# Moving GpSimd's fills of padding, and its product of gate and bias, in a rotation, attention and MLP block on eight cores

## The chip, the cores and the metric

The kernel runs on the eight NeuronCores of one Trainium2 chip. Each core computes 256 of the 2 x 1024 tokens; four cores share a batch entry, and each of them computes keys and values for all of its 1024 tokens. No core talks to another. The metric is the device time of the slowest core in microseconds (us). A core has five instruction queues that run at the same time and meet in semaphores: TensorE (PE; its weight loads are PEld), VectorE (DVE), ScalarE (ACT), GpSimd (POOL) and SyncE (SP), which here only issues DMAs.

## The reference, cut to what matters

Per token row `x` of 288 features, with one conditioning vector per batch entry:

```python
U, _ = qr(P)                          # P: 288 x 64
R = expm(A(silu(cond) @ W.T + b))     # A: skew-symmetric 64 x 64
z = x @ U
x = x + (z @ R - z) @ U.T
sh1, sc1, g1, sh2, sc2, g2 = split(silu(cond) @ w_mod + b_mod, 6)
q, k, v = heads((ln(x) * (1 + sc1) + sh1) @ w_qkv + b_qkv)   # 16 heads of 18
q, k = ln(q) * g_q, ln(k) * g_k
x = x + g1 * (softmax(q @ k.T * 18 ** -0.5) @ v @ w_proj + b_proj)
x = x + g2 * (gelu((ln(x) * (1 + sc2) + sh2) @ w1 + b1) @ w2 + b2)
```

## The kernel before, in words

The program is written engine by engine, in one block each, and each engine runs its own list in order. What one engine needs of another it waits for on a semaphore (`wait_ge`). So the order of GpSimd's list around the change is simply the order of the lines.

The first half of the time is an elimination. The orthonormal basis of `P` is not formed column by column, but from two 64 x 64 matrices, here called Z and M, that are eliminated in eight blocks (numbered 0 to 7) of eight pivots each. VectorE carries it: for each pivot a reciprocal (`z_rcp`, L1639), a product and a subtraction (`z_blk`, L1658), and the same for M with four slots of lag. ScalarE gives the square roots of the pivots (`inv_root`, L715) and the scaled rows. Between blocks there is a trip over TensorE: VectorE's block goes there (L1092 for M), comes back as rows (`m_rows`, L1732) and updates the rest. At the end of each block VectorE stores the signs of M's pivots (`signs`, L1701, a single operation with two scalars on 64 x 8), and GpSimd corrects the inverse roots in five small operations (`inverse_rows`, L546 to L554, the last of which writes `W_plus`).

Beside the elimination TensorE and ScalarE do other work in fixed slots: the modulation, the matrix exponential, the products of tokens with weights, and the splits of weights into a high and a low half-precision part. The low parts are finished by accumulating DMAs, which GpSimd issues (L492, `add_low`).

When both matrices are done, VectorE writes `W_sb` (L1841) from `W_plus` and `signs`. TensorE turns it (L1358), multiplies it with the exponential and with itself (L1362, L1365) and then rotates the coordinates of all tokens. From there the row statistics follow (`rstd`, L623 on GpSimd), the normalising of queries and keys, their splits into parts in `q_split` and `k_split` (ScalarE L996, which waits for the padding), attention, and the MLP.

The four fills of this change are L597 and L598 (ones and zeros beside the 18 values of each head in `v_op`; in the profile `a_x`, the arena that it lies in) and L601 and L602 (zeros behind the parts in `q_split` and `k_split`, in the arena `a_w`). The product is L606, `gate_bias`, the MLP's gate times its bias; GpSimd itself reads it when it makes `x_gb` (L686) near the end.

Of the kernel before, what the change touches and what calls it, by code (L numbers as in the profile page):

```python
# [15 lines left out]
ALU = mybir.AluOpType  # L16
# [6 lines left out]
NH, HD = 16, 18  # L23
# [11 lines left out]
PARTS = 3  # L35
REM3 = PARTS * REM
BIAS_ROW = REM3
ROWS = 64
# [28 lines left out]
ROW_LOADS = 16 * 6  # L67
# [24 lines left out]
def build(nc, x_own, x_t, cond_t, P, P_t, W_fold, b_fold, w_mod, b_mod_cols, b_mod, w_qkv, b_qkv, g_q, g_k,  # L92
          w_proj, b_proj, w1, b1_cols, w2, b2, out):
    with ExitStack() as ctx:
        def sb(name, shape, dt=F32):
            return ctx.enter_context(nc.sbuf_tensor(name, shape, dt))

        def sem(name):
            return ctx.enter_context(nc.semaphore(name))
# [23 lines left out]
        def cut(arena, at, *shape, dt=F32, rows=P128):  # L123
            n = int(np.prod(shape)) // (1 if dt == F32 else 2)
            view = arena[0:rows, at:at + n]
            if dt != F32:
                view = view.bitcast(dt)
            if len(shape) == 1:
                return view
            names = "abcd"[:len(shape)]  # L130
            return view.rearrange(f"p ({' '.join(names)}) -> p {' '.join(names)}", **dict(zip(names, shape)))
# [26 lines left out]
        v_op = cut(a_x, 0, KT, NH, 32)  # L158
# [6 lines left out]
        q_split = cut(a_w, 2592, QT, NH, ROWS, dt=F16)  # L165
        k_split = cut(a_w, 3616, 2, NH, ROWS, dt=F16)
# [44 lines left out]
        gate = sb("gate", [P128, 2, H])  # L211
        b2_row, gate_bias, bp_row = sb("b2_row", [P128, H]), sb("gate_bias", [P128, H]), sb("bp_row", [P128, H])
# [53 lines left out]
        wf_loaded, fold_loaded, rows_loaded, x_loaded = sem("wf_loaded"), sem("fold_loaded"), sem("rows_loaded"), sem("x_loaded")  # L266
# [8 lines left out]
        xl_ready, sums_kept, z0_psum, z0_kept, pmean_psum = sem("xl_ready"), sem("sums_kept"), sem("z0_psum"), sem("z0_kept"), sem("pmean_psum")  # L275
        ptwo_ready, pc_ready, cols_psum, cols_step, shift_ready = sem("ptwo_ready"), sem("pc_ready"), sem("cols_psum"), sem("cols_step"), sem("shift_ready")
        wsum_ready, wcen_step, cb_psum, cb_kept, wmod_ready = sem("wsum_ready"), sem("wcen_step"), sem("cb_psum"), sem("cb_kept"), sem("wmod_ready")
        wh_ready, wl_ready, pw_psum, pw_kept, pwh_ready = sem("wh_ready"), sem("wl_ready"), sem("pw_psum"), sem("pw_kept"), sem("pwh_ready")
        pwl_ready, pth_ready, ptl_ready, a0_psum, a0_kept = sem("pwl_ready"), sem("pth_ready"), sem("ptl_ready"), sem("a0_psum"), sem("a0_kept")
        gate_psum, gate_kept, gate_ready, angles_psum, angles_kept = sem("gate_psum"), sem("gate_kept"), sem("gate_ready"), sem("angles_psum"), sem("angles_kept")  # L280
# [6 lines left out]
        v_ready, pad_ready, split_step, t_psum, op_ready = sem("v_ready"), sem("pad_ready"), sem("split_step"), sem("t_psum"), sem("op_ready")  # L287
# [8 lines left out]
        wsums_psum, wsums_step, fix_loaded, gate_loaded, cb_loaded = sem("wsums_psum"), sem("wsums_step"), sem("fix_loaded"), sem("gate_loaded"), sem("cb_loaded")  # L296
# [8 lines left out]
        def subs(s):  # L305

            return (BLK - 1) * (s // BLK) + min(s % BLK + 1, BLK - 1)
# [127 lines left out]
        def _(pool):  # L435
# [54 lines left out]
            def add_low(to, src, signal):  # L490

                pool.dma_start(to, src, accum_op=ALU.add).then_inc(signal, 16)  # L492
# [47 lines left out]
            def inverse_rows(b):  # L540

                cols, n = slice(BLK * b, BLK * b + BLK), 5 * b
                diag = z_blk[:, b % Z_SLOTS, :, :].rearrange("p a j -> p (a j)")[:, 0:BLK * (BLK + 2):BLK + 3]
                pool.wait_ge(z_root, BLK * b + BLK)
                pool.wait_ge(z_sub_ok, subs(BLK * b + BLK - 1))
                pool.tensor_tensor(inv_sq[:, 0, :], inv_root[:, cols], inv_root[:, cols], ALU.mult).then_inc(wplus_step, 1)  # L546
                pool.wait_ge(wplus_step, n + 1)
                pool.tensor_tensor(inv_sq[:, 1, :], inv_sq[:, 0, :], diag, ALU.mult).then_inc(wplus_step, 1)
                pool.wait_ge(wplus_step, n + 2)
                pool.tensor_scalar(inv_sq[:, 0, :], inv_sq[:, 1, :], -0.5, 1.5, ALU.mult, ALU.add).then_inc(wplus_step, 1)  # L550
                pool.wait_ge(wplus_step, n + 3)
                pool.tensor_tensor(r_rs[:, cols], inv_root[:, cols], inv_sq[:, 0, :], ALU.mult).then_inc(wplus_step, 1)
                pool.wait_ge(wplus_step, n + 4)
                pool.tensor_tensor(W_plus[:, cols], z_blk[:, b % Z_SLOTS, :, BLK + 1], r_rs[:, cols], ALU.mult).then_inc(wplus_step, 1)  # L554


            def low_w1():
                low = slice(REM, 2 * REM)
                pool.wait_ge(w1_half, 6)
                for c in range(2):  # L560
                    add_low(w1_l[:, c, :], w1_sb[:, c, :], w1_split)
                add_low(w1_h[low, 2, :], w1_sb[low, 2, :], w1_split)
# [30 lines left out]
            pool.tensor_tensor(sum_hl[:, 1, :], sum_rows[:, :], sum_hl[:, 0, :], ALU.subtract).then_inc(wsums_step, 1)  # L593
            inverse_rows(3)

            pool.wait_ge(xl_ready, 32)
            pool.memset(v_op[:, :, :, HD:HD + 1], 1.0).then_inc(pad_ready, 1)  # L597
            pool.memset(v_op[:, :, :, HD + 1:32], 0.0).then_inc(pad_ready, 1)  # L598
            pool.wait_ge(wsums_psum, 1)
            pool.wait_ge(wl_ready, 32)  # L600
            pool.memset(q_split[:, :, :, PARTS * HD:ROWS], 0.0).then_inc(pad_ready, 1)  # L601
            pool.memset(k_split[:, :, :, PARTS * HD:ROWS], 0.0).then_inc(pad_ready, 1)  # L602

            pool.wait_ge(rows_loaded, ROW_LOADS)
            pool.wait_ge(gate_loaded, 32)
            pool.tensor_tensor(gate_bias[:, :], gate[:, 1, :], b2_row[:, :], ALU.mult).then_inc(gate_ready, 1)  # L606
            low_w1()
            low_wp()

# [8 lines left out]
            pool.wait_ge(pwh_ready, 2)  # L618
            add_low(pw_l[0:D, 0:3 * H + 1], pw[0:D, 0:3 * H + 1], pwl_ready)
            inverse_rows(7)  # L620

            pool.wait_ge(mean_step, 3)
            pool.tensor_tensor(rstd[:, 0:QT], var[:, 0:QT], neg_half[:, 0:QT], ALU.pow).then_inc(rstd_step, 1)  # L623
# [45 lines left out]

            pool.tensor_copy(turn_by[:, :, :], ident[:, :].unsqueeze(1).broadcast_to([P128, GROUPS, P128])).then_inc(pad_ready, 1)  # L670

            pool.tensor_tensor(bp_row[:, :], bp_row[:, :], gate[:, 0, :], ALU.mult).then_inc(gate_ready, 1)
            pool.wait_ge(gate_ready, 2)
            pool.tensor_tensor(gate[:, 0, :], gate[:, 0, :], unscale_by[:, :].broadcast_to([P128, H]), ALU.mult).then_inc(gate_ready, 1)
# [375 lines left out]
        def _(pe):  # L1050
# [166 lines left out]
            def fill(n):  # L1217

                for _, i in zip(range(n), passes):
                    input_weights(i)  # L1220
# [386 lines left out]
        def _(dve):  # L1607
# [321 lines left out]
            def first_low(i):  # L1929

                high, _, low = split_parts(i)
                dve.wait_ge(norm_ready, i + 1)
                dve.wait_ge(high_ready, 2 * i + 1)
                dve.tensor_tensor(low, a0_qk[:, i, :].rearrange("p (h d) -> p h d", d=HD), high, ALU.subtract).then_inc(split_step, 1)
# [254 lines left out]
```

## Time and profile before

| | us |
|---|---|
| median of 3 runs | 227.55 |
| their range | 227.29 to 228.89 |
| profiled execution, its own time | 228.63 |
| its span, on core 4, the slowest | 226.8 |
| spans of the eight cores | 222.4 to 226.8 |
| PE busy / DVE busy / ACT busy / POOL busy on core 4 | 177.7 / 152.4 / 130.9 / 67.7 |

The span runs from a core's first to its last instruction, and the time of an execution has something around it. Busy time says little here, since the work goes through stages that have different engines as their bound. The chain of waits, followed back from the last instruction, says which engine that is in each stage; the instructions in order of time say how long each one took and what ended the idle time before it. Every core runs the same program, so the same instruction can be compared over eight cores.

### The profile page before, as it was taken

To read this page: it belongs to the slowest core of one execution; us is meant where nothing else is said; L and a number is where in the kernel's file an instruction comes from. 1 tells how busy PE (TensorE), PEld (TensorE's weight loads), DVE (VectorE), ACT (ScalarE), POOL (GpSimd) and SP (SyncE) were. 2 spreads that over 40 slices of the span, in tenths; PEclk is the share of its full clock that TensorE was granted. 3 is DMA by queue.
4 is the path that set the end of the run, shared out by engine and by line. 5 is a ranking of instruction groups with operands and counts; after the bars stand their busy time and mean duration, and the time that the engine had idled before them with its cause. 6 is when DMAs were issued, how large, how long until landed. Compare 5 with 4: busy or idle time off the path is not lost.

```text
span 226.8 us, 4543 instructions; the slowest of 8 cores (222.4 to 226.8 us)
## 1 busy us (share of the span) xinstructions
PE 177.7 (78%) x1377; PEld 100.7 (44%) x1377; DVE 152.4 (67%) x799; ACT 130.9 (58%) x362; POOL 67.7 (30%) x159
## 2 busy tenths in 40 slices
PE   1527247778952999979989899969989999868990
PEld 0413123434420354455655657725334334757870
DVE  0684279869866775586879739999887522786811
ACT  2721646599699729952437224883768889105400
POOL 2770057200057803230011103234444562060000
PEclk9999999999995555555587999999999999999986
DMA  2999999985996889903003000000000000000001
GB/s 30 211 255 290 219 218 229 190 60 113 244 271 74 28 52 119 107 5 39 4 1 20 0 3 0 1 0 3 0 3 0 4 4 6 0 0 3 0 29 31
DMA packets 8840, 16.26 MB, mean 72 GB/s; under 512 B 2080, under 2 KB 6603, under 8 KB 8524
## 3 DMA queue, kind: packets, MB, share of 16 engines
q1 hardware_dynamic: 7308, 13.19, 29.3%
q0 software_dynamic: 1504, 2.73, 10.3%
q8 instruction: 13, 0.21, 0.4%
q14 instruction: 15, 0.12, 0.2%
HBM read 12.14 MB, written 0.29 MB: 55 GB/s over the span
## 4 chain that ended last, share of the span: by engine, by line
PE 34%; SPq 23%; DVE 15%; ACT 10%; issue 9%; DMA 4%; POOL 2%; POOLq 0%; ACTq 0%; DVEq 0%
SPq L392 10%; PE ps L1210 5%; SPq L374 5%; PE ps L1452 4%; DMA a_mod<-in_w 4%; PE ps L1596 4%; PE ps L1588 3%; SPq L401 3%; SPq L376 2%; PE ps L1438 2%; ACT a_prob L1012 2%; PE ps L1256 2%; PE ps L1134 1%; PE ps L1187 1%; PE ps L1426 1%
## 5 line engine op out<-in xcount | busy, mean ns | idle before, releaser
L1012 ACT ACTIVATE a_prob<-ps 128x1024 f32<-128x1024 f32 x32 | 31.4, 1027 | 10.2 <-PE ps L1438 10.2
L1452 PE MATMUL ps<-a_prob,a_x 128*32 128x256 f32 x256 | 20.2, 391 | 1.0 <-POOL a_x L649 0.8
L1210 PE MATMUL ps<-a_wh,a_x 128*128 128x288 f16 x72 | 20.9, 354 | 0.0
L722 ACT ACTIVATE r_rows<-z_blk,inv_root 64x9 f32<-64x9 f32 (+3 forms) x64 | 18.1, 286 | 0.0
L715 ACT ACTIVATE inv_root<-z_rcp 64x1 f32<-64x1 f32 x64 | 12.5, 195 | 9.8 <-DVE z_rcp L1639 9.2
L726 ACT ACTIVATE a<-ps 128x288 f32<-128x288 f32 (+7 forms) x28 | 10.4, 387 | 8.5 <-PE ps L1213 5.7
L1658 DVE SCALAR_TENSOR_TENSOR z_blk<-z_prod,z_rcp,z_blk 64x63 f32<-64x63 f32 (+6 forms) x56 | 13.8, 246 | 0.9
L1438 PE MATMUL ps<-a_mod 64*128 64x256 f16 x128 | 13.7, 273 | 0.8 <-DVE a_mod L1951 0.6
L1711 DVE SCALAR_TENSOR_TENSOR m_blk<-m_prod,m_rcp,m_blk 64x64 f32<-64x64 f32 (+6 forms) x56 | 13.5, 241 | 0.4
L1668 DVE SCALAR_TENSOR_TENSOR m_pos<-m_blk 64x9 f32<-64x9 f32 (+7 forms) x63 | 10.0, 158 | 4.2 <-ACT m_blk L710 3.1
L1210 PE MATMUL ps<-a_wh,a_prob 128*128 128x288 f16 x36 | 12.7, 353 | 0.0
L1311 PE MATMUL ps<-ident 128*128 128x128 f32 x98 | 12.4, 277 | 0.0
L1648 DVE TENSOR_TENSOR z_prod<-z_blk 64x63 f32<-64x63 f32 (+6 forms) x56 | 10.8, 193 | 1.9 <-ACT z_blk L701 1.9
L1311 PEld LDWEIGHTS ps<-ident 128*128 128x128 f32 x98 | 11.6, 192 | 0.8 <-issue 0.7
L1675 DVE TENSOR_TENSOR m_rest<-r_rows,m_blk 64x9 f32<-64x9 f32 (+7 forms) x63 | 9.5, 152 | 2.9 <-ACT r_rows L722 2.9
L1681 DVE SCALAR_TENSOR_TENSOR w_rows<-m_pos,m_rest 64x9 f32<-64x9 f32 (+7 forms) x63 | 10.0, 159 | 2.2
L1695 DVE TENSOR_TENSOR m_prod<-m_blk,w_rows 64x64 f32<-64x64 f32 (+6 forms) x56 | 11.1, 197 | 0.0
L1639 DVE RECIPROCAL z_rcp<-z_blk 64x1 f32<-64x1 f32 x64 | 9.7, 152 | 1.1
L1687 DVE RECIPROCAL m_rcp<-w_rows 64x1 f32<-64x1 f32 x63 | 9.5, 151 | 1.1
L546 POOL TENSOR_TENSOR inv_sq<-inv_root 64x8 f32<-64x8 f32 x8 | 2.5, 315 | 24.5 <-ACT inv_root L715 24.4
L1210 PEld LDWEIGHTS ps<-a_wh,a_x 128*128 128x128 f16 x72 | 7.6, 112 | 4.3 <-issue 0.6
L1106 PE MATMUL ps<-a_mod,silu 96*32 96x288 f32 x36 | 6.2, 687 | 4.2 <-DMA a_mod<-in_w_mod 4.2
(336 smaller groups left out, 469.3 us busy)
## 6 DMA issues: line engine op xcount, KB each, us to landing
a_prob<-in_W_fold SPq DMA_DIRECT2D x1, 2304.0 KB, 25.9
a_mod<-in_w_mod SPq DMA_DIRECT2D x1, 1944.0 KB, 11.7
a_prob<-in_w SPq DMA_DIRECT2D x1, 1296.0 KB, 7.8
a_x<-in_x_own SPq DMA_DIRECT2D x1, 1152.0 KB, 36.5
a_mod<-in_w SPq DMA_DIRECT2D x1, 1152.0 KB, 16.0
a_x<-in_x_t SPq DMA_DIRECT2D x1, 1024.0 KB, 13.6
a_w<-in_w_qkv SPq DMA_DIRECT2D x1, 864.0 KB
a_w<-a_prob POOLq DMA_DIRECT2D x3, 216.0 KB, 5.1
```

What stands on the lines that cost most here:

```text
L374: sp.dma_start(to[:, 0:2, :], src[0:2 * P128, :].rearrange("(c p) n -> p c n", p=P128)).then_inc(signal, 16)
L392: sp.dma_start(Pt_two[D * r:D * r + D, :], P_t).then_inc(rows_loaded, 16)
L715: act.activation(inv_root[:, s:s + 1], z_rcp[:, s:s + 1], ACT.Sqrt).then_inc(z_root, 1)
L722: act.activation(r_rows[:, b % 2, k, k:BLK + 1], z_blk[:, b % Z_SLOTS, k, k:BLK + 1], ACT.Copy, scale=inv_root[:, s:s + 1]).then_inc(r_row ...
L1012: act.activation(prob[:, n % SLOTS, :], ps[:, slot:slot + 2, :].rearrange("p a q -> p (a q)"), ACT.Exp, scale=HD ** -0.5).then_inc(exp_don ...
L1210: pe.matmul(to, xs[:, c, tokens], w[:, c, cols], start=(pas == 0), stop=False)
L1311: pe.matmul(ps[:, bank, 0:P128], ident[:, :], ident[:, :], start=True, stop=True)
L1438: mm = pe.matmul(ps[:, 2 * (n % 2) + e, OWN * h:OWN * h + OWN], k_op[rows, 2 * u + h, tile(t)], q_op[rows, 2 * u + h, :], start=True, stop ...
L1452: mm = pe.matmul(ps[32 * h:32 * h + 32, 4 + u // 2, OWN * (u % 2):OWN * (u % 2) + OWN], v_op[:, t, HG * u + h, :], prob[:, n % SLOTS, at:a ...
L1658: dve.scalar_tensor_tensor(out=rest, in0=z_prod[:, 0:n, 0:n + 2], scalar=z_rcp[:, s:s + 1], in1=rest, op0=ALU.mult, op1=ALU.subtract, reve ...
L1695: dve.tensor_tensor(m_prod[:, 0:n, 0:n], m_blk[:, k + 1:BLK + 1, k:k + 1].broadcast_to([D, n, n]), w_rows[:, k:k + 1, k + 1:BLK + 1].broad ...
L1711: dve.scalar_tensor_tensor(out=rest, in0=m_prod[:, 0:n, 0:n], scalar=m_rcp[:, s:s + 1], in1=rest, op0=ALU.mult, op1=ALU.subtract, reverse1 ...
```

## The change

GpSimd's list is put in another order. Nothing is added or removed, and the other four engines' lists are the same. The four fills go from behind `inverse_rows(3)` to behind `inverse_rows(7)`, the last, ahead of the row statistics. The product goes from behind the fills to behind GpSimd's last values of the attention (`values`, L649) and the copy to `turn_by`. Each takes its waits with it.

```diff
             inverse_rows(3)
 
-            pool.wait_ge(xl_ready, 32)
-            pool.memset(v_op[:, :, :, HD:HD + 1], 1.0).then_inc(pad_ready, 1)
-            pool.memset(v_op[:, :, :, HD + 1:32], 0.0).then_inc(pad_ready, 1)
-            pool.wait_ge(wsums_psum, 1)
-            pool.wait_ge(wl_ready, 32)
-            pool.memset(q_split[:, :, :, PARTS * HD:ROWS], 0.0).then_inc(pad_ready, 1)
-            pool.memset(k_split[:, :, :, PARTS * HD:ROWS], 0.0).then_inc(pad_ready, 1)
-
-            pool.wait_ge(rows_loaded, ROW_LOADS)
-            pool.wait_ge(gate_loaded, 32)
-            pool.tensor_tensor(gate_bias[:, :], gate[:, 1, :], b2_row[:, :], ALU.mult).then_inc(gate_ready, 1)
             low_w1()
             low_wp()
...
             inverse_rows(7)
+
+            pool.wait_ge(xl_ready, 32)
+            pool.memset(v_op[:, :, :, HD:HD + 1], 1.0).then_inc(pad_ready, 1)
+            pool.memset(v_op[:, :, :, HD + 1:32], 0.0).then_inc(pad_ready, 1)
+            pool.wait_ge(wsums_psum, 1)
+            pool.wait_ge(wl_ready, 32)
+            pool.memset(q_split[:, :, :, PARTS * HD:ROWS], 0.0).then_inc(pad_ready, 1)
+            pool.memset(k_split[:, :, :, PARTS * HD:ROWS], 0.0).then_inc(pad_ready, 1)
 
             pool.wait_ge(mean_step, 3)
...
             pool.tensor_copy(turn_by[:, :, :], ident[:, :].unsqueeze(1).broadcast_to([P128, GROUPS, P128])).then_inc(pad_ready, 1)
 
+            pool.wait_ge(rows_loaded, ROW_LOADS)
+            pool.wait_ge(gate_loaded, 32)
+            pool.tensor_tensor(gate_bias[:, :], gate[:, 1, :], b2_row[:, :], ALU.mult).then_inc(gate_ready, 1)
             pool.tensor_tensor(bp_row[:, :], bp_row[:, :], gate[:, 0, :], ALU.mult).then_inc(gate_ready, 1)
```

GpSimd's list behind block 3 of the elimination, the old place, as a piece of the difference between the two orders:

```order
 L552 TENSOR_TENSOR r_rs<-inv_root,inv_sq 64x8
 L554 TENSOR_TENSOR W_plus<-z_blk,r_rs 64x8
-L597 MEMSET a_x 128x128
-L598 MEMSET a_x 128x128x13
-L601 MEMSET a_w 128x32x10
-L602 MEMSET a_w 128x32x10
-L606 TENSOR_TENSOR gate_bias<-gate,b_row 128x288
 L492 DMA w_l<-a_mod 128x1152 x2
 L492 DMA w_h<-a_mod 32x1152
```

The DMAs of w1's low parts now follow W_plus directly.

GpSimd's list behind block 7, the last, in the changed kernel (the two operations behind the fills were L623 and L628 before):

```order
L554 TENSOR_TENSOR W_plus<-z_blk,r_rs 64x8
L612 MEMSET a_x 128x128
L613 MEMSET a_x 128x128x13
L616 MEMSET a_w 128x32x10
L617 MEMSET a_w 128x32x10
L620 TENSOR_TENSOR rstd<-var,neg_half 128x2
L625 TENSOR_TENSOR a<-a,gains_q 128x288 x2
```

The fills stand between the last W_plus and `rstd`, which followed each other directly before.

GpSimd's list at the end of the attention in the changed kernel (`a_expm` is the arena of `turn_by`, `a_x` that of the residual's rows):

```order
L646 TENSOR_TENSOR a_x<-tv,rstd 128x16x18
L667 COPY a_expm<-ident 128x512
L671 TENSOR_TENSOR gate_bias<-gate,b_row 128x288
L672 TENSOR_TENSOR bp_row<-bp_row,gate 128x288
L674 TENSOR_TENSOR gate<-gate,unscale_by 128x288
L677 TENSOR_TENSOR a_x<-a_x,bp_row 128x288 x2
```

The product, L671 now, stands ahead of the three row products, which followed the copy directly before.

## Rows read from the trace of the kernel before

**Rows 1.** Timeline of GpSimd, core 4, block 3: start, duration, operation [idle before].
```profile
71.22 0.20 POOL L554 TENSOR_TENSOR W_plus<-z_blk,r_rs 64x8 f32<-64x8 f32 x1
...
71.53 1.64 POOL L598 MEMSET a_x<- 128x1664 f32 x1
...
73.42 0.36 POOL L602 MEMSET a_w<- 128x320 f16 x1
73.75 0.79 POOL L606 TENSOR_TENSOR gate_bias<-gate,b_row 128x288 f32<-128x288 f32 x1
74.48 1.77 POOL L492 DMA_DIRECT2D w_l<-a_mod  x2
```

**Rows 2.** Timeline of VectorE, core 4, the same stretch.
```profile
72.44 0.27 DVE L1658 SCALAR_TENSOR_TENSOR z_blk<-z_prod,z_rcp,z_blk 64x63 f32<-64x63 f32 x1
...
72.94 0.86 DVE L1701 TENSOR_SCALAR signs<-m_blk 64x8 f32<-64x8 f32 x1
...
73.86 0.74 DVE L1658 SCALAR_TENSOR_TENSOR z_blk<-z_prod,z_rcp,z_blk 64x48 f32<-64x48 f32 x1
74.64 0.15 DVE L1639 RECIPROCAL z_rcp<-z_blk 64x1 f32<-64x1 f32 x1
75.71 0.28 DVE L1732 COPY m_rows<-ps 8x128 f32<-8x128 f32 x1 [0.92 <-PE ps L1092]
```

**Rows 3.** Timeline of VectorE, core 3, the same instructions.
```profile
70.08 0.26 DVE L1701 TENSOR_SCALAR signs<-m_blk 64x8 f32<-64x8 f32 x1
...
70.68 0.15 DVE L1639 RECIPROCAL z_rcp<-z_blk 64x1 f32<-64x1 f32 x1
72.85 0.28 DVE L1732 COPY m_rows<-ps 8x128 f32<-8x128 f32 x1 [2.01 <-PE ps L1092]
```

**Rows 4.** Chain of waits, core 4, 72 to 76: start, duration, link.
```profile
75.46 0.21 PE ps L1092 x2
```

**Rows 5.** Timeline of ScalarE, core 4.
```profile
76.20 0.20 ACT L715 ACTIVATE inv_root<-z_rcp 64x1 f32<-64x1 f32 x1
...
145.01 0.44 ACT L996 ACTIVATE a_w<-a 128x288 f16<-128x288 f32 x1
```

**Rows 6.** Timeline of GpSimd, core 4, behind block 7.
```profile
127.37 0.20 POOL L554 TENSOR_TENSOR W_plus<-z_blk,r_rs 64x8 f32<-64x8 f32 x1
135.73 0.73 POOL L623 TENSOR_TENSOR rstd<-var,neg_half 128x2 f32<-128x2 f32 x1 [8.16 <-DVE var L1865]
```

**Rows 7.** Timeline of VectorE, core 4, the end of the elimination.
```profile
129.08 0.16 DVE L1701 TENSOR_SCALAR signs<-m_blk 64x8 f32<-64x8 f32 x1
129.27 0.22 DVE L1841 SCALAR_TENSOR_TENSOR W_sb<-W_plus,signs 64x64 f32<-64x64 f32 x1
```

**Rows 8.** Timeline of TensorE, core 4, behind it.
```profile
129.54 0.33 PE L1358 MATMUL ps<-ident,W_sb 64*64 64x64 f32 x2 [0.95 <-DVE W_sb L1841]
```

**Rows 9.** Timeline of VectorE, core 7, block 3.
```profile
69.08 0.86 DVE L1701 TENSOR_SCALAR signs<-m_blk 64x8 f32<-64x8 f32 x1
```

**Rows 10.** Timeline of GpSimd, core 6, block 7.
```profile
126.67 0.20 POOL L554 TENSOR_TENSOR W_plus<-z_blk,r_rs 64x8 f32<-64x8 f32 x1
```

**Rows 11.** Timeline of VectorE, core 6, block 7.
```profile
127.87 0.16 DVE L1701 TENSOR_SCALAR signs<-m_blk 64x8 f32<-64x8 f32 x1
```

**Rows 12.** Timeline of GpSimd, core 3, block 3.
```profile
68.67 1.64 POOL L598 MEMSET a_x<- 128x1664 f32 x1
```

**Rows 13.** Timeline of GpSimd, core 4, behind the attention.
```profile
187.65 0.80 POOL L677 TENSOR_TENSOR a_x<-a_x,bp_row 128x288 f32<-128x288 f32 x1
198.94 0.25 POOL L681 TENSOR_SCALAR var_eps<-mean_var 128x1 f32<-128x1 f32 x1 [10.49 <-DVE mean_var L2080]
```

**Rows 14.** Timeline of VectorE, core 4, the end of the attention.
```profile
190.34 0.69 DVE L2048 COPY a<-ps 128x512 f32<-128x512 f32 x1 [4.70 <-PE ps L1452]
```

**Rows 15.** Windows, core 4: length, busy (count) PE, PEld, DVE, ACT, POOL, clock, DMA, GB/s.
```profile
122.00:126.00 4.00, 4.00 (x21) 2.36 (x20) 3.76 (x32) 1.86 (x10) 0.00 (x0) 0.57 0.43 28
200.00:204.00 4.00, 2.11 (x18) 1.73 (x17) 3.42 (x9) 0.25 (x1) 2.61 (x5) 1.00 0.00 0
```

## The prediction, made before the changed kernel ran

> **What bounds the kernel now.** I read the chain of waits first, then VectorE (DVE), GpSimd (POOL) and TensorE (PE) in order of time around the places that GpSimd leaves and enters, and then the same instructions on other cores. The chain is no single engine: loads, then ScalarE (ACT) scaling weights and TensorE's passes, then VectorE's pivots, and so on to the end. So a microsecond counts only in the stretch where its engine is the link.
>
> The work to be moved stands on core 4, the slowest, between W_plus (71.22 to 71.42) and 74.54: the fills, the large one from 71.53 to 73.17, the last from 73.42 to 73.78, then the product of gate and bias from 73.75 [rows 1]. VectorE feels it. Its `signs` (L1701) takes 0.86 there and ends at 73.80, 0.02 behind the last fill; the subtraction behind it, beside the product, takes 0.74 [rows 2]. On core 3 `signs` takes 0.26, and from its start to the next pivot's reciprocal it is 0.60 (70.08 to 70.68) [rows 3], against 1.70 (72.94 to 74.64) on core 4 [rows 2]. The stall is thus worth 1.10 us of VectorE's time. The subtraction on 64x63 at 72.44 stands beside the large fill and takes only 0.27 [rows 2]: a fill does not hold every VectorE instruction up. `signs`, one SBUF source, is held by it.
>
> **What the removal gives: nothing, I say.** Behind the stalled reciprocal VectorE's next instruction is the copy `m_rows`. It is in order and waits for TensorE's L1092, 0.92 us of it idle [rows 2]. That matmul is a link of the chain at 75.46 [rows 4], behind TensorE's own queue of passes, which had waited for ScalarE; none of these waits for `signs` or for the stalled reciprocal. The other reader of that reciprocal, ScalarE's square root, starts at 76.20 with no idle time before it: ScalarE was busy with something else until then [rows 5]. Core 3 is the case without the stall, in the same execution: there the wait in front of `m_rows` is 2.01 [rows 3], longer by 1.09. What the stall does not take, the wait does. Term: 0.00.
>
> **What else moves in that stretch.** The DMAs that split w1 and w_proj stood behind the product and were issued from 74.48 on [rows 1]. They can start up to 3.06 us earlier (74.48 less W_plus's end, 71.42), or no earlier at all where they wait for ScalarE's halves. Their results are first read in the stage of head splits, which begins around 145.01 [rows 5], some 70 us later. The fills' first waiter, ScalarE's L996, starts at that same 145.01 [rows 5]; they will be done 15 us ahead of it. Both 0.00. The fills also go behind GpSimd's other DMAs of that stretch (for the basis, w2 and the products with it, as the order rows and the code show): those come no later for it. The semaphores that fills and product wait for had all been signalled at the old place, so no wait is added on GpSimd. SyncE's queue waits for `pad_ready`'s fifth step, the copy to `turn_by`, ahead of which nothing is put.
>
> **What the new place of the fills costs.** GpSimd is free behind the last W_plus: that starts at 127.37, and the next instruction, `rstd`, waits until 135.73 for VectorE [rows 6]. The four fills need 2.56 us from W_plus's start to their end (71.22 to 73.78) [rows 1] and would end at 129.93, so `rstd` and what is queued behind it lose nothing. But VectorE is not free. The last block's `signs` starts at 129.08, takes 0.16, and `W_sb` at 129.27 follows it at once [rows 7]. On TensorE the matmul on `W_sb` then has stood idle 0.95 us for it [rows 8]: this is the chain, with the rest of the basis and the rotation of all tokens behind it. From W_plus to `signs` it is 1.71 us here (127.37 to 129.08), and 1.72 at the old place (71.22 to 72.94): the tail of a block takes VectorE the same time, so the fills meet `signs` in the same phase, still in the large one (it would run to 129.32). The stall that cost nothing beside the pivots is repeated where nothing hides it.
>
> Its size: `signs` ended 2.58 us behind W_plus's start (73.80 less 71.22); 127.37 plus 2.58 is 129.95 instead of 129.24. That is 0.71; the two durations give 0.86 less 0.16, 0.70. I take 0.70, as core 4 shows this phase; the same 0.86 or 0.87 stands on seven of the eight cores, core 4's row and core 7's, the last, stand for them [rows 2, 9]. The bounds: the lower is core 3's 0.26 less 0.16, 0.10 [rows 3]; the upper is core 6, whose last W_plus starts at 126.67 and `signs` at 127.87 [rows 10, 11]: 126.67 plus 2.58 less 128.03 is 1.22. A gain at the new place is excluded, because no instruction leaves it. VectorE's other instructions there are of the kind at 72.44 or read a single column; I take them at the durations they have.
>
> The Trainium skill's page "SBUF — State Buffer" (🔬 SBUF: two separate sides) says that GpSimd and a VectorE operation in a 2-port mode lock each other out "for the whole instruction" and that the first to start gets the ports. By that `signs` would wait for the fill in flight alone and go ahead of the two small ones, and the sum would be +0.10. Core 3 agrees: there `signs` ends at 70.34, 0.03 behind the large fill's end at 70.31 [rows 3, 12]. The other seven cores do not.
>
> **What the product costs at its new place.** It goes in front of the last row products: 0.79 us later for everything up to the last x_res add (187.65 plus 0.80), so 189.24 instead of 188.45, and GpSimd is then idle until 198.94, 10.49 us of it [rows 13]. VectorE, whose reads it could hold up, is idle from its last copy until 190.34, 4.70 us [rows 14]. Term 0.00; its only reader comes behind it on its own queue.
>
> **The sum.** 0.00 + 0.00 + 0.70 + 0.00 = +0.70. Durations are from one execution of 228.63 us (span 226.8 and 1.83 around it): that one would be 229.33. It lies 1.08 above the median of the runs, 227.55, which is what I add to: 228.25. What one can tell from no change in this kernel is about 1%, 2.28 us; +0.70 is within it.
>
> **Rivals.**
>
> *The small stall.* `signs` slips in behind the large fill, as on core 3: +0.10, 227.65. For it: one core of eight. Against: seven cores, and the slowest core sets the time. It decides by whether the next fill is already on its way when the large one ends. The Trainium skill's rule above (SBUF — State Buffer) speaks for it as well.
>
> *Faster.* The pivots' stall of 1.10 us was on the way to the end after all, on the core that ends last, and the fills at the new place are let through early: 227.55 less 1.10, 226.45. It holds from the point at which VectorE reaches `m_rows` later than L1092 is done. Against it are the 0.92 us that VectorE still waits there after the stall, on the slowest core, and core 3 [rows 2, 3].
>
> *Slower.* TensorE idles longer ahead of `W_sb`: 0.95 plus 0.70, 1.65 us, and the granted clock falls to its lower level there. Price: from 122 to 126 the mean granted clock was 0.57 (of the levels 2.4 and 1.2 GHz) with TensorE busy all along [rows 15]. At 0.57 of full rate, 4 us lose 1.72 us of work. If the same fall came behind `W_sb`, where TensorE is again the link, it would be 0.70 plus 1.72, 2.42: 229.97. Against: from 200 to 204 TensorE was busy just 2.11 of 4 us, and the clock held 1.00 [rows 15]. It decides whether that one wait makes the stretch emptier than this one.
>
> The change may also not do what it says (take the fills from beside the chain): that is my forecast itself.
>
> **The numbers.** Forecast (with its own bounds) 0.70; small stall 0.12; faster 0.08; slower by the clock 0.10. The first two hold 0.82 of the chance. Without error they lie from 227.65 to 228.77 (upper bound 1.22). The median of before is itself known to some 0.8 (runs from 227.29 to 228.89): the range is 226.9 to 229.6. Faster by over 1% is under 225.27: beyond the faster case unless a reading helps, 0.04. Slower by over 1% is above 229.83: half of the clock case and a little of the forecast's upper end, 0.07. Within 1%: 0.89.
>
> **What will show it.** Right: the block-3 `signs` back at 0.16 with the wait ahead of `m_rows` near 2.0; the last `signs` at about 0.86, `W_sb` some 0.7 later behind the last W_plus, TensorE's idle time ahead of it near 1.65; `rstd` still waiting on VectorE. Wrong: the last `signs` at 0.16 or 0.26; `m_rows` starting earlier than 4.49 us behind block 3's W_plus (75.71 less 71.22); a granted clock under 1.00 from 128 to 134.

## The result and the profile after

| | us |
|---|---|
| changed kernel, median of 4 runs | 233.06 (232.53 to 233.72) |
| kernel before, median of 4 runs beside it | 227.42 (226.85 to 228.89) |
| ratio, 95% interval | 1.0249 (1.0207 to 1.0291) |
| profiled execution of the changed kernel | 233.72, span 231.9 on core 3 |

The change costs 5.64 us. The forecast was 0.70, and the measured time lies above its range. In some executions, whatever the kernel, the cores of a die run longer at a lower granted clock; the ratios leave these out and the medians don't, so the two can differ by up to 0.8%. The page of the profile after, for core 3, the slowest: the span, busy times, and the granted clock of TensorE in 40 slices of 5.8 us each.

```profile
span 231.9 us, 4543 instructions; the slowest of 8 cores (226.2 to 231.9 us)
...
PE 185.6 (80%) x1377; PEld 105.6 (46%) x1377; DVE 152.1 (66%) x799; ACT 130.6 (56%) x362; POOL 67.5 (29%) x159
...
PEclk9999999999965555555668755997999999997998
```

The same strip of the kernel before, core 4, in slices of 5.7 us:

```profile
PEclk9999999999995555555587999999999999999986
```

TensorE is busy 185.6 us, against 177.7 before, with the same instructions. The long run of low slices in the elimination stands in both. The 0.57 of [rows 15] is not part of it: on core 4 that run had ended by 116, the clock stood at 1.00 from there to 122, and a short drop followed. New are the two 5s in slices 24 and 25, from 133 to 145: that is where the time went.

**The old place.** VectorE and GpSimd on core 3 in order of time, as in [rows 1 to 3]:

```profile
71.39 0.15 DVE L1701 TENSOR_SCALAR signs<-m_blk 64x8 f32<-64x8 f32 x1
...
74.16 0.28 DVE L1732 COPY m_rows<-ps 8x128 f32<-8x128 f32 x1 [2.02 <-PE ps L1092]
...
128.19 0.95 DVE L1701 TENSOR_SCALAR signs<-m_blk 64x8 f32<-64x8 f32 x1
129.18 0.22 DVE L1841 SCALAR_TENSOR_TENSOR W_sb<-W_plus,signs 64x64 f32<-64x64 f32 x1
...
196.58 0.69 DVE L2048 COPY a<-ps 128x512 f32<-128x512 f32 x1 [4.70 <-PE ps L1452]
```

```profile
69.67 0.20 POOL L554 TENSOR_TENSOR W_plus<-z_blk,r_rs 64x8 f32<-64x8 f32 x1
71.72 1.77 POOL L492 DMA_DIRECT2D w_l<-a_mod  x2 [1.86 <-ACT a_mod L726]
...
126.56 0.20 POOL L554 TENSOR_TENSOR W_plus<-z_blk,r_rs 64x8 f32<-64x8 f32 x1
126.70 0.31 POOL L612 MEMSET a_x<- 128x128 f32 x1
126.87 1.64 POOL L613 MEMSET a_x<- 128x1664 f32 x1
128.45 0.36 POOL L616 MEMSET a_w<- 128x320 f16 x1
128.76 0.36 POOL L617 MEMSET a_w<- 128x320 f16 x1
138.53 0.73 POOL L620 TENSOR_TENSOR rstd<-var,neg_half 128x2 f32<-128x2 f32 x1 [9.41 <-DVE var L1865]
...
191.63 0.80 POOL L671 TENSOR_TENSOR gate_bias<-gate,b_row 128x288 f32<-128x288 f32 x1
193.89 1.56 POOL L677 TENSOR_TENSOR a_x<-a_x,bp_row 128x288 f32<-128x288 f32 x2
205.19 0.25 POOL L681 TENSOR_SCALAR var_eps<-mean_var 128x1 f32<-128x1 f32 x1 [9.73 <-DVE mean_var L2080]
```

The stall at the old place is gone: `signs` takes 0.15 there, and 0.15 or 0.16 on all eight cores, against 0.86 [rows 2]. Yet `m_rows` starts 4.49 behind block 3's W_plus (74.16 less 69.67), to the hundredth what it was with the stall (75.71 less 71.22) [rows 1, 2]; its wait is 2.02, on all eight cores. At the new place `signs` takes 0.95 and ends at 129.14, 0.02 behind the last fill. Over the eight cores it takes 0.87 to 1.38. `W_sb` starts 2.62 behind W_plus (129.18 less 126.56), against 1.90 on core 4 before [rows 6, 7]: 0.72 later.

**Behind it.** TensorE and ScalarE on core 3. L1311 is `keep_clock` (L1356): six repeated products (12 rows) that nobody reads, which TensorE runs between its last dense product, L1210, and the wait for `W_sb`.

```profile
126.20 0.29 PE L1210 MATMUL ps<-a_wh,a_x 128*128 128x288 f16 x1
126.33 1.50 PE L1311 MATMUL ps<-ident 128*128 128x128 f32 x12
129.45 0.32 PE L1358 MATMUL ps<-ident,W_sb 64*64 64x64 f32 x2 [1.62 <-DVE W_sb L1841]
...
155.57 1.94 ACT L1012 ACTIVATE a_prob<-ps 128x1024 f32<-128x1024 f32 x2 [0.63 <-PE ps L1438]
```

The same two ends on core 3 of the kernel before:

```profile
127.70 0.22 DVE L1841 SCALAR_TENSOR_TENSOR W_sb<-W_plus,signs 64x64 f32<-64x64 f32 x1
...
148.43 1.94 ACT L1012 ACTIVATE a_prob<-ps 128x1024 f32<-128x1024 f32 x2 [0.64 <-PE ps L1438]
```

From `W_sb` to the first exponential of the attention it was 20.73 us (148.43 less 127.70); now it is 26.39 (155.57 less 129.18). **That is 5.66 us, behind the wait that the forecast priced, not in it.** The windows of core 3, from before `W_sb` on in the changed kernel and behind it in the one before (length, busy time and count of PE, PEld, DVE, ACT, POOL, granted clock, DMA share, GB/s):

```profile
124.00:130.00 6.00, 4.37 (x36) 3.18 (x34) 4.96 (x28) 1.68 (x7) 3.34 (x9) 0.99 0.00 0
130.00:144.00 14.00, 14.00 (x56) 8.06 (x54) 6.56 (x20) 3.71 (x10) 2.18 (x3) 0.53 0.01 1
144.00:150.00 6.00, 6.00 (x44) 4.51 (x44) 3.36 (x11) 2.51 (x5) 0.00 (x0) 0.95 0.00 0
```

```profile
128.00:142.00 14.00, 13.96 (x93) 9.32 (x94) 9.32 (x27) 6.21 (x14) 2.55 (x3) 1.00 0.00 1
```

In 14 us TensorE is busy throughout in both. At a granted clock of 1.00 it gets through 93 matmuls, at 0.53 through 56. A mean of 0.53 between the levels 1.00 and 0.50 (2.4 and 1.2 GHz) puts the clock at the lower one for 0.94 of the 14 us, 13.2 us; the 0.95 of the next window adds 0.6, so some 13.7 us in all. In the window ahead of it, with the wait itself, the mean is still 0.99: the clock fell behind L1358, not in the wait. Six of the eight cores show the fall (2 to 7), each with 26.38 to 26.40. Cores 0 and 1 do not: from `W_sb` to the exponential they take 20.73, with the same wait (1.63 and 1.55). Core 1 in the same window:

```profile
130.00:144.00 14.00, 13.96 (x95) 9.34 (x94) 9.52 (x28) 6.22 (x14) 2.55 (x3) 1.00 0.01 1
```

The time is that of the slowest core, here core 3, which fell. The chain of waits says where the 5.66 us are lost. On both cores it goes over TensorE from L1358 to the end of the last L1372; that link on core 3, which fell, and on core 1, which held:

```profile
139.98 1.72 PE ps L1372 x4
```

```profile
136.62 0.88 PE ps L1372 x4
```

From L1358 to there it is 12.25 us on core 3 (129.45 to 141.70) and 7.76 on core 1 (129.74 to 137.50). So 4.49 of the 5.66 us are lost while TensorE is the link. The other 1.2 come between there and the exponential, where the chain has stretches that it can put down to no engine; what holds them isn't told apart.

### The profile page after: what moved, and what is told of

Same layout as the page of the kernel before. It is cut to its first block, busy times and chain, and to the rows that moved or that the text cites. A ratio compares the mean times of both kernels' runs of the same rounds, so it can differ in the third digit from the quotient of the medians.

```text
span 231.9 us, 4543 instructions; the slowest of 8 cores (226.2 to 231.9 us)
## 1 busy us (share of the span) xinstructions
PE 185.6 (80%) x1377; PEld 105.6 (46%) x1377; DVE 152.1 (66%) x799; ACT 130.6 (56%) x362; POOL 67.5 (29%) x159
## 4 chain that ended last, share of the span: by engine, by line
PE 40%; SPq 22%; DVE 11%; ACT 10%; issue 9%; DMA 4%; POOL 2%; POOLq 0%; ACTq 0%; DVEq 0%
SPq L392 9%; PE ps L1210 6%; PE ps L1452 5%; SPq L376 5%; DMA a_mod<-in_w 4%; PE ps L1596 3%; ACT a_prob L1012 3%; PE ps L1438 3%; PE ps L1588 3%; SPq L401 3%; PE ps L1311 2%; PE ps L1256 2%; SPq L374 2%; PE ps L1426 2%; PE ps L1378 2%
## 5 line engine op out<-in xcount | busy, mean ns | idle before, releaser
L1210 PE MATMUL ps<-a_wh,a_x 128*128 128x288 f16 x72 | 22.5, 380 | 0.0
L1452 PE MATMUL ps<-a_prob,a_x 128*32 128x256 f32 x256 | 20.8, 400 | 1.0 <-ACT a_prob L1012 1.0
L1311 PE MATMUL ps<-ident 128*128 128x128 f32 x98 | 15.1, 315 | 0.0
L1311 PEld LDWEIGHTS ps<-ident 128*128 128x128 f32 x98 | 14.4, 231 | 1.5 <-issue 1.5
L1658 DVE SCALAR_TENSOR_TENSOR z_blk<-z_prod,z_rcp,z_blk 64x63 f32<-64x63 f32 (+6 forms) x56 | 13.3, 238 | 0.9
L1210 PE MATMUL ps<-a_wh,a_prob 128*128 128x288 f16 x36 | 13.6, 378 | 0.0
L1648 DVE TENSOR_TENSOR z_prod<-z_blk 64x63 f32<-64x63 f32 (+6 forms) x56 | 10.2, 182 | 1.9 <-ACT z_blk L701 1.9
L1210 PEld LDWEIGHTS ps<-a_wh,a_x 128*128 128x128 f16 x72 | 8.0, 118 | 4.9 <-issue 0.8
```

Source lines behind the costliest of these rows:

```text
L1210: pe.matmul(to, xs[:, c, tokens], w[:, c, cols], start=(pas == 0), stop=False)
L1311: pe.matmul(ps[:, bank, 0:P128], ident[:, :], ident[:, :], start=True, stop=True)
L1452: mm = pe.matmul(ps[32 * h:32 * h + 32, 4 + u // 2, OWN * (u % 2):OWN * (u % 2) + OWN], v_op[:, t, HG * u + h, :], prob[:, n % SLOTS, at:a ...
L1658: dve.scalar_tensor_tensor(out=rest, in0=z_prod[:, 0:n, 0:n + 2], scalar=z_rcp[:, s:s + 1], in1=rest, op0=ALU.mult, op1=ALU.subtract, reve ...
```

## Experiments

Below, "the wait" is TensorE's idle time ahead of L1358, and "the stretch" is the time from the end of its last dense product (L1210) to L1358, with L1311's repeated products and the wait in it. Before, the stretch is about 2.24 (1.74 on core 6), after it is 2.89 to 2.98. "A core falls" means that its clock drops within 3 us behind L1358 and stays low for over 6 us. Drops that begin later, most of them of some 3.4 us, stand in every kernel, the one before too, and are not counted. One that begins 12 to 14 us behind L1358 makes the way from `W_sb` to the exponential 21.70 on core 6 of the kernel before, and 21.61 to 22.03 on one or two cores of five kernels below. Cores are counted in the one profiled execution of each kernel. Each ratio is to the kernel before on the same chip.

### One part of the change at a time

Only the product is moved:

```diff
-            pool.tensor_tensor(gate_bias[:, :], gate[:, 1, :], b2_row[:, :], ALU.mult).then_inc(gate_ready, 1)
             low_w1()
...
+            pool.tensor_tensor(gate_bias[:, :], gate[:, 1, :], b2_row[:, :], ALU.mult).then_inc(gate_ready, 1)
             pool.tensor_tensor(bp_row[:, :], bp_row[:, :], gate[:, 0, :], ALU.mult).then_inc(gate_ready, 1)
```

> Only the product of gate and bias is moved; the fills stay behind block 3. Theory (the fills stall `signs` behind block 7, TensorE's wait for `W_sb` grows from 0.9 to 1.6 us, and the granted clock falls behind it): no difference from the kernel before, within 1 us; the wait ahead of L1358 stays near 0.9, the clock near 1.00 from 128 to 144. Rival 1 (the product at its new place, or GpSimd's DMAs issued 0.8 us earlier, costs the time): +2 to +6 us.

Measured: 227.79 us, ratio 1.0006 (0.9972 to 1.0041). The wait is as before on seven cores (on core 0 TensorE comes too late to wait), and the clock is 0.98 or more in the 14 us behind it: no core falls. The product costs nothing at its new place. Only the fills are moved:

```diff
...
-            pool.memset(v_op[:, :, :, HD:HD + 1], 1.0).then_inc(pad_ready, 1)
...
             inverse_rows(7)
...
+            pool.memset(v_op[:, :, :, HD:HD + 1], 1.0).then_inc(pad_ready, 1)
...
```

> Only the fills are moved behind block 7; the product stays at its old place. Theory: as the whole change, +4.5 to +6.5 us, `signs` behind block 7 at 0.9 to 1.4 us, the wait ahead of L1358 near 1.6, clock at 0.5 behind it on most cores. Rival 1 (the product's new place does it): within 1 us of the kernel before. Rival 2 (stall alone, without the clock): +0.7 to +1.2 us.

Measured: 233.2 us, ratio 1.0239 (1.0166 to 1.0313), the whole loss. The wait is 1.61 to 1.66, and seven of eight cores fall (one of them, core 3, for a shorter time: 23.76 from `W_sb` to the exponential). Core 1 in its timeline of VectorE and of TensorE, and in its windows:

```profile
128.45 1.34 DVE L1701 TENSOR_SCALAR signs<-m_blk 64x8 f32<-64x8 f32 x1
```

```profile
130.10 0.33 PE L1358 MATMUL ps<-ident,W_sb 64*64 64x64 f32 x2 [1.66 <-DVE W_sb L1841]
```

```profile
131.00:145.00 14.00, 14.00 (x56) 8.47 (x55) 7.08 (x20) 3.71 (x10) 2.18 (x3) 0.53 0.00 1
```

### The same stall, with TensorE kept busy

The changed kernel, with twice as many repeated products in front of the wait:

```diff
-BASIS_IDLE, COORDINATES_IDLE = 6, 12
+BASIS_IDLE, COORDINATES_IDLE = 12, 12
```

> The whole change, with 12 instead of 6 repeated matmuls (L1311) on TensorE ahead of the matmul on `W_sb`; they add 1.5 us of work at the full clock, so the wait falls from 1.6 to about 0.1. Theory (the length of that wait makes the clock fall): the clock stays at 1.00 up to 144 on the cores where it had risen by then, and only the stall is left, +0.7 to +1.5 us against the kernel before. Rival 2 (the clock falls for another reason, or the fills cost time in another place): still +4.5 to +6.5 us.

Measured: 228.83 us, ratio 1.0063 (1.0021 to 1.0104). Core 0 of it: `signs` is held as in the changed kernel, the products fill 2.84 us, the wait is 0.28, the clock stays.

```profile
127.89 0.88 DVE L1701 TENSOR_SCALAR signs<-m_blk 64x8 f32<-64x8 f32 x1
```

```profile
125.95 2.84 PE L1311 MATMUL ps<-ident 128*128 128x128 f32 x24
129.07 0.32 PE L1358 MATMUL ps<-ident,W_sb 64*64 64x64 f32 x2 [0.28 <-DVE W_sb L1841]
```

```profile
130.00:144.00 14.00, 13.96 (x94) 9.48 (x94) 9.97 (x29) 6.62 (x15) 2.55 (x3) 1.00 0.01 1
```

No core falls. With the stall there and the fall gone, about 1.4 us are left (0.63% of 227.11, its interval 0.5 to 2.4). The stall, which the forecast put at 0.70, is in them, but perhaps not alone: on core 3, the slowest here, TensorE came late to the added products, so that L1358 starts 0.61 behind `W_sb` in place of 0.27, and a short drop follows. How the 1.4 divide isn't told apart. The rest of the loss, some 4.2 of 5.64, goes with the fall.

### The fills at the new place, with no stall

In the changed kernel the last block's `signs` is written as an operation with two SBUF sources:

```diff
-                dve.tensor_scalar(signs[:, BLK * b:BLK * b + BLK], m_blk.rearrange("p a j -> p (a j)")[:, 0:BLK * (BLK + 1):BLK + 2],
-                                  0.0, -0.5, ALU.is_ge, ALU.add).then_inc(sign_ok, 1)
+                diag = m_blk.rearrange("p a j -> p (a j)")[:, 0:BLK * (BLK + 1):BLK + 2]
+                if b < BLOCKS - 1:
                     dve.tensor_scalar(signs[:, BLK * b:BLK * b + BLK], diag, 0.0, -0.5, ALU.is_ge, ALU.add).then_inc(sign_ok, 1)
+                else:
+                    dve.scalar_tensor_tensor(out=signs[:, BLK * b:BLK * b + BLK], in0=diag, scalar=0.0, in1=neg_half[0:D, 0:BLK],
+                                             op0=ALU.is_ge, op1=ALU.add).then_inc(sign_ok, 1)
```

> The whole change, with the last block's `signs` computed by an operation with two SBUF sources (scalar_tensor_tensor: is_ge 0, plus a tile of -0.5) instead of two scalars; the values are the same. Theory (a fill holds up only VectorE operations with one SBUF source that use both ports): `signs` takes 0.16 to 0.2 beside the fills, the wait ahead of L1358 is back at 0.9, the clock holds, and the time is that of the kernel before, within 1 us. Rival 3 (any VectorE operation that meets the fills' end, or `W_sb`, is held up): still +4.5 to +6.5 us.

Measured: 227.18 us, ratio 1.0005 (0.9973 to 1.0038). VectorE, GpSimd and TensorE on core 3:

```profile
129.26 0.16 DVE L1705 SCALAR_TENSOR_TENSOR signs<-m_blk,neg_half 64x8 f32<-64x8 f32 x1
129.45 0.22 DVE L1845 SCALAR_TENSOR_TENSOR W_sb<-W_plus,signs 64x64 f32<-64x64 f32 x1
```

```profile
127.86 1.64 POOL L613 MEMSET a_x<- 128x1664 f32 x1
```

```profile
129.73 0.33 PE L1358 MATMUL ps<-ident,W_sb 64*64 64x64 f32 x2 [0.91 <-DVE W_sb L1845]
```

`signs` runs its 0.16 beside the large fill (which lasts from 127.86 to 129.50), the wait is 0.91 again (0.40 to 0.97 on the other cores that wait at all), and no core falls. This kernel has no stall at either place, and is still no faster than the one before: taking the fills from beside the pivots is worth nothing that could be measured (the interval leaves 0.6 us at most), as forecast.

### How much of the fills it takes

Moved alone, in the kernel before: the two small fills (`q_split`, `k_split`), or the two on `v_op`.

```diff
...
             inverse_rows(7)
+
+            pool.wait_ge(wsums_psum, 1)
+            pool.wait_ge(wl_ready, 32)
+            pool.memset(q_split[:, :, :, PARTS * HD:ROWS], 0.0).then_inc(pad_ready, 1)
+            pool.memset(k_split[:, :, :, PARTS * HD:ROWS], 0.0).then_inc(pad_ready, 1)
```

> Only the two small fills (q_split, k_split) are moved behind block 7; the large one and the product stay. They end about 0.8 us behind W_plus's start, before `signs` begins (1.2 to 1.7 behind it). Theory (only a fill in flight when `signs` is to start holds it up): `signs` behind block 7 at 0.16, no change of the time, within 1 us. Rival (any work on GpSimd at that place makes the time): +2 us or more.

Measured: 228.2 us, ratio 1.0029 (0.9981 to 1.0077). `signs` takes 0.16, since the fills are over before it starts (126.53 and 126.93 on core 0); no core falls.

```diff
...
             inverse_rows(7)
 
+            pool.wait_ge(xl_ready, 32)
+            pool.memset(v_op[:, :, :, HD:HD + 1], 1.0).then_inc(pad_ready, 1)
+            pool.memset(v_op[:, :, :, HD + 1:32], 0.0).then_inc(pad_ready, 1)
```

> Only the fills of v_op (the small strip of ones and the large one of zeros) are moved behind block 7; q_split's and k_split's fills and the product stay. The large one ends 1.95 us behind W_plus's start: `signs` takes 0.25 where it starts 1.7 behind W_plus, and 0.75 to 0.9 where it starts 1.2 behind it. Theory: the wait ahead of L1358 is then 1.0 to 1.62, so the clock falls on some cores or on none; +0.1 to +5.7 us, with the fall on just those cores whose wait is longest. Rival (a fall that doesn't follow the wait): falls on cores with a wait near 0.9.

Measured: 228.46 us, ratio 1.0019 (0.9982 to 1.0056). `signs` takes 0.27 to 0.78 and ends with the large fill. Core 1 has one of the longest, on VectorE and then TensorE:

```profile
128.28 0.77 DVE L1701 TENSOR_SCALAR signs<-m_blk 64x8 f32<-64x8 f32 x1
```

```profile
129.35 0.33 PE L1358 MATMUL ps<-ident,W_sb 64*64 64x64 f32 x2 [1.01 <-DVE W_sb L1841]
```

The wait is 0.95 to 1.04 on seven cores (0.27 on core 4, where TensorE is late), and no core falls. It is the row of all four that pushes `W_sb` far enough.

### Is it the length of the wait?

My theory by now was that the wait alone decides. In the kernel before, the wait can be made longer with nothing else late, by fewer repeated products:

```diff
-BASIS_IDLE, COORDINATES_IDLE = 6, 12
+BASIS_IDLE, COORDINATES_IDLE = 3, 12
```

> The kernel before, nothing moved, with 3 instead of 6 repeated matmuls (L1311) ahead of the matmul on `W_sb`. `signs` stays at 0.16 and `W_sb` comes no later, but TensorE's wait ahead of L1358 grows from 0.91 to about 1.66, the length that the whole change gives it. Theory (the length of that wait alone makes the clock fall): the clock at 0.5 behind it on most cores, 26.4 instead of 20.7 us from `W_sb` to the first exponential there, +4 to +6 us. Rival (the fall needs the late `W_sb` or the fills themselves): within 1 us of the kernel before.

> As the run before, with 4 repeated matmuls: a wait of about 1.41 us, between 0.91 (clock held on all cores) and 1.62 (fell on most). Theory: some cores fall, fewer than with 1.66; the slowest core sets the time, so +1 to +5.7 us. Rival: within 1 us of the kernel before.

Measured, with 3 products: 228.9 us, ratio 1.0051 (1.0000 to 1.0103); with 4 (the same edit): 229.25, ratio 1.0066 (1.0018 to 1.0115). Core 7 with 3, on TensorE and in its windows:

```profile
129.10 0.33 PE L1358 MATMUL ps<-ident,W_sb 64*64 64x64 f32 x2 [1.58 <-DVE W_sb L1841]
```

```profile
130.00:144.00 14.00, 13.97 (x95) 9.47 (x94) 9.95 (x29) 6.62 (x15) 2.54 (x3) 1.00 0.00 1
```

With 3 the wait is 1.50 to 1.58 on seven cores, as long as core 1's was in the changed kernel and as those of two cores that fall in a kernel further down (1.52 and 1.60); with 4 it is 0.85 to 1.36. No core falls in either profile. The theory fell short: I had expected a loss of 4 to 6 us with 3. What is measured is 1.2 and 1.5 us; whether single cores fell in executions that were not profiled, the runs do not show. What differs from the changed kernel is the stretch, which is 2.16 to 2.25 on these seven cores. The rest of the runs separate the two:

> The kernel before, nothing moved, without the repeated matmuls ahead of L1358: TensorE's wait there grows to about 2.4 us, `W_sb` is not late. Theory (a wait longer than about 1.6 us makes the clock fall, 1.58 and less does not): clock at 0.5 behind it on most cores, +4 to +6 us. Rival (the fall depends on how long TensorE is short of its dense work in all, 2.4 us here and in the kernel before, 3.1 in the whole change): no fall, within 1 us.

> The kernel before, nothing moved, with 2 repeated matmuls: the wait ahead of L1358 is about 1.8 us. Theory (a wait longer than about 1.6 us): falls on most cores, +4 to +6 us. Rival (the stretch from dense work to dense work, 2.4 us as before): no fall, within 1 us.

> The whole change, with 7 instead of 6 repeated matmuls: the wait ahead of L1358 shrinks from 1.62 to about 1.37 us; `W_sb` is as late as in the whole change. Theory (a wait longer than about 1.6 us): no fall, only the stall of `signs` is left, +0.7 to +1.2 us. Rival (the stretch from dense work to dense work, 3.1 us as in the whole change): still falls on some or most cores, +3 to +6 us.

The edit is the same line: 0 and 2 repeated products in the kernel before, 7 in the changed one. The first two lengthen the wait at the old stretch; the last shortens the wait at the new one.

- 0 products: 231.48 us, ratio 1.0192 (1.0132 to 1.0252). The wait is the whole stretch, 2.33 to 2.39 on six cores and 1.78 and 1.83 on the other two. Two cores fall, 4 (at a wait of 1.78, with 28.01 from `W_sb` to the exponential) and 5 (2.39, with 26.44), and six hold.
- 2 products: 229.04 us, ratio 0.9975 (0.9921 to 1.0028). The wait is up to 1.81; none falls.
- 7 products in the changed kernel: 232.33 us, ratio 1.0211 (1.0179 to 1.0243). The wait is 1.35 to 1.41, less than above, at a stretch of 2.91 to 2.96. Three cores fall, 2, 4 and 6.

With 2 products, core 3; with 7 in the changed kernel, core 6, which fell; each on TensorE and in its windows:

```profile
128.42 0.33 PE L1358 MATMUL ps<-ident,W_sb 64*64 64x64 f32 x2 [1.81 <-DVE W_sb L1841]
```

```profile
130.00:144.00 14.00, 13.96 (x96) 9.49 (x95) 10.41 (x29) 7.04 (x17) 2.55 (x3) 1.00 0.01 2
```

```profile
129.00 0.33 PE L1358 MATMUL ps<-ident,W_sb 64*64 64x64 f32 x2 [1.40 <-DVE W_sb L1841]
```

```profile
130.00:144.00 14.00, 14.00 (x56) 8.64 (x56) 7.08 (x20) 3.71 (x10) 2.19 (x3) 0.53 0.00 1
```

A wait of 1.81 held where one of 1.40 fell.

### A late W_sb without GpSimd

In the kernel before, VectorE makes a product that nobody reads, and `W_sb` waits for it:

```diff
...
+            dve.wait_ge(z0_kept, 2)
+            dve.tensor_tensor(tv[0:D, :, :].rearrange("p a h -> p (a h)"), z0T[:, 0:2 * H], z0T[:, T - 2 * H:T], ALU.mult).then_inc(late_ok, 1)
+            dve.wait_ge(late_ok, 1)
             dve.wait_ge(sign_ok, BLOCKS)
...
```

> The kernel before, nothing moved, with one extra VectorE product of 64 x 576 (two SBUF sources, a result that nothing reads) between the last `signs` and `W_sb`: about 0.7 us that make `W_sb` late, without GpSimd. TensorE's wait ahead of L1358 then is about 1.6 us behind the 6 repeated matmuls, as in the whole change. Theory (the late `W_sb` alone makes the clock fall; the fills only make it late): as the whole change, 26.4 instead of 20.7 us from `W_sb` to the first exponential on most cores, +4.5 to +6.5 us. Rival (the fills on GpSimd, or what they keep from it, have a part in the fall): +0.7 us.

Measured: 231.9 us, ratio 1.0161 (1.0121 to 1.0201). Core 7, VectorE, TensorE and the windows:

```profile
129.22 0.16 DVE L1701 TENSOR_SCALAR signs<-m_blk 64x8 f32<-64x8 f32 x1
129.30 0.74 DVE L1840 TENSOR_TENSOR tv<-z0T 64x576 f32<-64x576 f32 x1
130.07 0.22 DVE L1844 SCALAR_TENSOR_TENSOR W_sb<-W_plus,signs 64x64 f32<-64x64 f32 x1
```

```profile
130.35 0.33 PE L1358 MATMUL ps<-ident,W_sb 64*64 64x64 f32 x2 [1.60 <-DVE W_sb L1844]
```

```profile
131.00:145.00 14.00, 14.00 (x55) 8.01 (x53) 6.48 (x19) 3.71 (x10) 2.18 (x3) 0.52 0.00 1
```

`signs` is at 0.16, the fills are at their old place, and the fall is the same. On four cores the stretch is 2.85 or more, with a wait of 1.52 to 1.64: three of them fall, one for a shorter time (core 6, 23.76 to the exponential). The other four, with stretches from 1.69 to 2.71 and waits from 0.36 to 1.38, hold. So the fall needs nothing of GpSimd's: a late `W_sb` is enough.

### What the runs say together

| kernel | repeated products | stretch | wait | cores that fell |
|---|---|---|---|---|
| before | 6 | 2.16 to 2.27 (one 1.74) | 0.83 to 0.95 (one 0.40) | 0 of 8 |
| before | 4 | 1.74 to 2.24 | 0.85 to 1.36 | 0 of 8 |
| before | 3 | 2.16 to 2.25 (one 1.74) | 1.50 to 1.58 (one 1.07) | 0 of 8 |
| before | 2 | 1.66 to 2.25 | 1.22 to 1.81 | 0 of 8 |
| before | 0 | 2.33 to 2.39 | the same | 1 of 6 |
| before, late `W_sb` | 6 | 1.69 to 2.71 | 0.36 to 1.38 | 0 of 4 |
| before, late `W_sb` | 6 | 2.85 to 2.97 | 1.52 to 1.64 | 3 of 4 |
| after; fills alone | 6 | 2.89 to 3.00 | 1.55 to 1.66 | 13 of 16 |
| after | 7 | 2.91 to 2.96 | 1.35 to 1.41 | 3 of 8 |
| after | 12 | 2.95 to 2.97 (one 2.60) | 0.28 to 0.30 (one none) | 0 of 8 |

(With 0 products the two cores with a shorter wait are left out; one of these fell, at 1.78.) Neither column decides alone. A long wait in the old stretch held, but for single cores with no products in it, and the new stretch held where it was filled. What fell most was the longer stretch with the long wait in it. Why one core falls and another of the same kernel holds stays open: cores 0 and 1 of the changed kernel have waits and stretches like those of the six others. That a late `W_sb` brings the fall is shown; what exactly brings it is not.

No kernel here beats the one before. The changed kernel with the two-source `signs` has the change without its cost, at the same time as before.

## Why the prediction was wrong

- **Removal of the fills beside the pivots, 0.00: right.** `signs` is back at 0.16 and the wait at 2.02, as forecast; `m_rows` starts 4.49 behind W_plus with and without the stall, and the kernel with no stall at either place measured 1.0005.
- **DMAs of w1's and w_proj's low parts, 0.00: right.** They wait 1.86 for ScalarE and start 2.05 behind W_plus, against 3.26 before (74.48 less 71.22) [rows 1]: 1.2 earlier, inside the bounds, and nothing came of it.
- **Fills behind block 7, +0.70: right in place and size.** `signs` is held until the last fill ends, `W_sb` is 0.72 later on core 3, and the wait went from 0.95 [rows 8] to 1.55 to 1.65, the 1.65 that the prediction gave. The upper bound, 1.22, was met on the cores where `signs` takes 1.38 instead of 0.16.
- **Product behind the attention, 0.00: right.** GpSimd still idles 9.73 behind it, VectorE 4.70, and alone it measured 1.0006.
- **TensorE's clock behind the wait: this is the step that failed.** The sum has no term for it. The prediction named the mechanism in its rival "slower", at the right place: a longer idle time ahead of `W_sb`, and the clock falls behind it. But it priced this at 1.72 and gave it 0.10. The price came from 4 us at 0.57 [rows 15], on core 4 of the kernel before. These are the halves of that window:

```profile
122.00:124.00 2.00, 2.00 (x11) 1.27 (x11) 1.93 (x18) 1.13 (x7) 0.00 (x0) 0.53 0.86 55
124.00:126.00 2.00, 2.00 (x12) 1.09 (x10) 1.83 (x16) 0.73 (x5) 0.00 (x0) 0.61 0.00 0
```

The window holds a short drop: between the levels 1.00 and 0.50, means of 0.53 and 0.61 make some 3.4 us at the lower one. So the prediction took the size of one drop for that of another. The one behind `W_sb` lasted some 13.7 us, four times as long, and the measured price is 5.66. The chance, 0.10, rested on a stretch from 200 to 204 in which TensorE was busy 2.11 of 4 us and held [rows 15]. That showed that a thin stretch can hold, not that this one would, and the runs show thin stretches on either side. A better reading was in the kernel before: it spends six products that nobody reads on just this wait (`keep_clock`, L1356), so what lies in the stretch was worth counting product by product.

Of the sum, 0.72 and 5.66 make 6.38 for a core that falls; measured are 5.64 between the medians. The rest, 0.74, is not told apart from the scatter of the runs of before (226.85 to 228.89).

## What to carry to other kernels

Before work is put into an engine's idle stretch, look at what the other engines do in it: here GpSimd's 2.56 us of free time was the time in which VectorE finished the one value that TensorE stood waiting for. When a change lengthens TensorE's wait, price the clock by how long TensorE stays the link of the chain behind the wait, not by the wait or by a drop elsewhere: here 0.7 us of delay brought a loss of 5.6. If work must go there, change the kind of the operation it would hold up (two sources in place of one, 0.16 in place of 0.87 to 1.38), or keep the wait filled.

## What the runs showed of the hardware

- **A row of fills holds a one-source operation to the end of the row.** `signs` was held beyond the fill in flight, over two more fills, on all eight cores of the changed kernel; before, one core in eight was let in behind the large one [rows 3, 12]. The same values made with two SBUF sources went through at once, 0.16 beside the large fill. The Trainium skill's page "SBUF — State Buffer" (🔬 SBUF: two separate sides) says that a VectorE operation with two SBUF inputs is held only by a GpSimd operation that reads SBUF; a fill reads nothing, and the 0.16 agrees. It also has the first engine keep the ports for one whole instruction. Here the measurement goes further: up to 1.38 us over three fills.
- **A fall of the clock outlives its cause by far.** Behind a wait of 1.62 us on core 3 the clock stayed at its lower level for some 13.7 us with TensorE busy throughout (14.00 of 14.00 us). The Trainium skill's page "TensorE: Matmul & The Clock Gate" (A second HAM failure mode: psum-queue depth-cycling) tells of a kernel in which short idle times between groups of matmuls brought the clock down, and in which the loss lay in the way down and back up. The rows here agree that short idle time can be enough: it was a single wait of 1.62 us. Here the loss, 5.66 us, is that of the time at the lower level.
- **A drop comes in very unequal sizes.** On cores of one execution with waits of 1.55 to 1.65, the way from `W_sb` to the exponential took 20.73 or 26.38 to 26.40. Two cores of other kernels, one with the fills alone moved and one with the late `W_sb`, fell for a shorter time and took 23.76; one with no repeated products took 28.01. A drop of some 3.4 us, 12 to 14 us behind L1358, cost about 1 us (21.70 on core 6 of the kernel before).
